# Mixture-of-experts stages with four input buffers, a two-tile tail, and waits moved to their users

### What does this kernel compute?

```python
def ffn(hidden, w_router, w1_stack, w2_stack, ws1, ws2):     # hidden = layernorm(x)
    probs = softmax(x @ w_router.T)                          # 8 experts
    weight, idx = top_k(probs, 2); weight /= sum(weight)
    inter = square(relu(binned @ w1_stack[e].T))             # the tokens of expert e
    moe[token] += (inter @ w2_stack[e].T) * weight
    shared = square(relu(x @ ws1.T)) @ ws2.T                 # for every token, 512 wide
    return shared + moe
x = x + 0.5 * ffn(layernorm(x)); x = x + attention(layernorm(x)); x = x + 0.5 * ffn(layernorm(x))
```

### What was edited?

The expert steps get four input buffers in `wide` in place of two, their loads may run three steps ahead, and `goes_to` stands first in VectorE's step. The tail works in sixteen units of two tiles with four buffers. GpSimd takes the subtraction that makes `hl` for groups 6 and 7 (`rest`). The blanket waits ahead of the expert loop go to the instruction that needs each. The rows of groups 6 and 7 for the tail are normalized into another third of `wide`, the first of them now near the end of the expert loop. In the first part, VectorE normalizes the second group in place of ScalarE.

```diff
+    XS, YS, PART = 4, 4, 2
+    PARTS_Y = TILES // PART
     def ring(m):
-        return m % RING if m < GROUPS else RING - 1
+        return m % RING if m < GROUPS else 0
...
-        def e_rows(par):
-            return wide[:, par * 2 * RW:(par + 1) * 2 * RW]
+        def e_rows(e):
+            return wide[:, e % XS * 2 * RW:(e % XS + 1) * 2 * RW]
...
-        def y_rows(g):
-            ap = y_even[:, :] if g % 2 == 0 else wide[:, 0:TOP * GT * D]
-            return ap.rearrange("p (j n d) -> p j n d", j=TOP, n=GT)
+        def y_rows(u):
+            b, width = u % YS, TOP * PART * D
+            ap = y_low[:, b * width:(b + 1) * width] if b < YS // 2 else wide[:, XW2 + (b - YS // 2) * width:XW2 + (b - YS // 2 + 1) * width]
+            return ap.rearrange("p (j n d) -> p j n d", j=TOP, n=PART)
...
@@ tensor
-                if not first:
-                    pe.wait_ge(kept[0], 16 * 4)
-                pe.wait_ge(table_ready, 1)
-                pe.wait_ge(xl_ready, CB * GROUPS)
-                pe.wait_ge(out_added, 2 * EARLY)
                 for e in range(-2, STEPS + 1):
                     turn_in(e + 2)
                     widen(e + 1)
                     turn_hidden(e)
                     narrow(e - 1)
+                transposes(GROUPS)
+                for f in range(FSB):
+                    up(EARLY, f)
+                transposes(GROUPS + 1)
                 pe.wait_ge(e_out, STEPS)
                 for q in range(EARLY, GROUPS):
-                    transposes(q + 2)
-                    if q > EARLY:
-                        for f in range(FSB):
-                            down(q - 1, f)
-                    for f in range(FSB):
-                        up(q, f)
-                for f in range(FSB):
-                    down(GROUPS - 1, f)
+                    for f in range(FSB):
+                        down(q, f)
+                    if q == EARLY:
+                        for f in range(FSB):
+                            up(GROUPS - 1, f)
...
@@ scalar
                 normal(0)
                 high(0)
-                normal(1)
+                normal(2)
                 copy_logits(0)
                 high(1)
-                normal(2)
...
-                normal(GROUPS)
-                act.wait_ge(out_ready, 2 * EARLY)
-                for i in range(2):
-                    act.wait_ge(moved[i], 16 * TOP * GT * len(range(i, GROUPS, RING)))
                 for e in range(-2, STEPS + 1):
                     high_in(e + 2)
+                    if e == STEPS - 1:
+                        normal(GROUPS)
                     relu_step(e + 1)
                     high_step(e)
                     result(e - 1)
                 high(GROUPS)
+                normal(GROUPS + 1)
                 for f in range(FSB):
                     relu(EARLY, f)
                     if f:
                         high_hidden(EARLY, f - 1)
                 high_hidden(EARLY, FSB - 1)
-                normal(GROUPS + 1)
-                scale(0)
                 high(GROUPS + 1)
-                scale(1)
+                for u in range(FSB):
+                    scale(u)
                 for f in range(FSB):
                     relu(GROUPS - 1, f)
                     if f:
                         high_hidden(GROUPS - 1, f - 1)
-                        scale(1 + f)
+                    scale(FSB + f)
                 high_hidden(GROUPS - 1, FSB - 1)
-                for g in range(FSB + 1, GROUPS):
-                    scale(g)
+                for u in range(2 * FSB, PARTS_Y):
+                    scale(u)
...
@@ vector
+                normal(1)
                 low(0)
                 low(1)
...
                 for e in range(-2, STEPS + 1):
+                    goes_to(e + 2)
                     low_in(e + 2)
                     square_step(e + 1)
                     rest_step(e)
-                    goes_to(e + 2)
...
                 for f in range(FSB):
                     square(EARLY, f)
-                    if f:
-                        rest(EARLY, f - 1)
-                rest(EARLY, FSB - 1)
+                low(GROUPS + 1)
                 v.wait_ge(gate_ready, 1)
                 mix(0)
-                low(GROUPS + 1)
                 mix(1)
                 add(EARLY)
+                mix(2)
+                mix(3)
+                moments(0)
+                moments(1)
                 for f in range(FSB):
                     square(GROUPS - 1, f)
-                    if f:
-                        rest(GROUPS - 1, f - 1)
-                        mix(1 + f)
-                    if f > 1:
-                        moments(f - 2)
+                    mix(FSB + f)
+                    moments(2 + f)
+                for u in range(2 * FSB, PARTS_Y):
+                    mix(u)
+                    moments(u - 2)
+                    if u == 2 * FSB + 1:
+                        add(GROUPS - 1)
...
@@ gpsimd
+                def rest(q, f):
+                    g.wait_ge(hh_ready, q * FSB + f + 1)
+                    g.tensor_tensor(hl[f][:, :], h[f][:, :], hh[f][:, :].bitcast(F32), ALU.subtract).then_inc(hl_ready, 1)
+                def sum_up(u):
+                    g.wait_ge(c_mixed, PART * (u + 1))
+                    g.wait_ge(out_added, 2 * (u * PART // GT + 1))
+                    xs = k["x"][:, u * PART * D:(u + 1) * PART * D].rearrange("p (n d) -> p n d", n=PART)
+                    g.tensor_tensor(xs, xs, y_rows(u)[:, 0, :, :], ALU.add).then_inc(c_added, 1)
+                for f in range(FSB):
+                    rest(EARLY, f)
+                for u in range(FSB):
+                    sum_up(u)
+                for f in range(FSB):
+                    rest(GROUPS - 1, f)
+                    sum_up(FSB + f)
+                for u in range(2 * FSB, PARTS_Y):
+                    sum_up(u)
...
@@ sync
                 for e in range(STEPS):
-                    need(sp, e_xT, e - 1)
-                    need(sp, e_index, e - 1)
+                    need(sp, e_xT, e - XS + 1)
+                    need(sp, e_index, e - XS + 1)
...
-                for q in range(GROUPS + 2):
-                    if q < GROUPS:
-                        need(sp, c_added, q - 1)
+                for u in range(PARTS_Y + YS):
+                    if u < PARTS_Y:
+                        need(sp, c_added, u - YS + 1)
                         for j in range(TOP):
-                            sp.dma_start(y_rows(q)[:, j, :, :], yv[:, j, q * GT:(q + 1) * GT, :]).then_inc(y_in[q % 2], 16)
+                            sp.dma_start(y_rows(u)[:, j, :, :], yv[:, j, u * PART:(u + 1) * PART, :]).then_inc(y_in[u % YS], 16)
```

More of the change, by code:

```diff
@@ L394, in ffn @@
         with ExitStack() as over:
-            y_even = sb(over, ph + "y_even", [P, TOP * GT * D])
+            y_low = sb(over, ph + "y_low", [P, YS // 2 * TOP * PART * D])
             h = [sb(over, f"{ph}h{i}", [P, GN]) for i in range(FSB)]
@@ L423, in ffn @@
         psX, psH = psT, [psL, psR]
+        xn_again = s("xn_again")
         xn_ready, xT_ready, xh_ready, xl_ready = s("xn_ready"), s("xT_ready"), s("xh_ready"), s("xl_ready")
@@ L433, in ffn @@
         moved = [s(f"moved{i}") for i in range(RING)]
-        e_in, e_stored = ([s(f"e_{n}{i}") for i in range(2)] for n in ("in", "stored"))
+        e_in, e_stored = [s(f"e_in{i}") for i in range(XS)], [s(f"e_stored{i}") for i in range(2)]
         e_xT, e_xh, e_xl, e_up, e_relu, e_h = (s("e_" + n) for n in ("xT", "xh", "xl", "up", "relu", "h"))
         e_hT, e_hh, e_hl, e_down, e_out, e_index = (s("e_" + n) for n in ("hT", "hh", "hl", "down", "out", "index"))
-        y_in = [s(f"y_in{i}") for i in range(2)]
+        y_in = [s(f"y_in{i}") for i in range(YS)]
         c_scaled, c_mixed, c_added, stored = s("c_scaled"), s("c_mixed"), s("c_added"), s("stored")
@@ L451, in xl, with e_tag @@
             return xhl[buf(m)][:, CB * GN:2 * CB * GN]
-        def e_rows(par):
-            return wide[:, par * 2 * RW:(par + 1) * 2 * RW]
-        def e_tag(par, which):
-            return e_rows(par).rearrange("p (i d) -> p i d", d=RW)[:, :, D + which]
+        def e_rows(e):
+            return wide[:, e % XS * 2 * RW:(e % XS + 1) * 2 * RW]
+        def e_tag(e, which):
+            return e_rows(e).rearrange("p (i d) -> p i d", d=RW)[:, :, D + which]
         def e_result(par):
-            return wide[:, XW2 + par * 2 * D:XW2 + (par + 1) * 2 * D]
+            return wide[:, 2 * XW2 + par * 2 * D:2 * XW2 + (par + 1) * 2 * D]
         def e_x(par):
@@ L468, in arrived @@
         def arrived(e):
[L469 removed]
+            return 32 * (e // XS + 1)
         def step_in(e):
             return 0 <= e < STEPS
[L474 to L476 removed]
+        def y_rows(u):
+            b, width = u % YS, TOP * PART * D
+            ap = y_low[:, b * width:(b + 1) * width] if b < YS // 2 else wide[:, XW2 + (b - YS // 2) * width:XW2 + (b - YS // 2 + 1) * width]
+            return ap.rearrange("p (j n d) -> p j n d", j=TOP, n=PART)
```

(106 more changed lines are left out.)

### Where does the old version spend its time?

How to read it: one execution, slowest core, us unless ns; L and a number is a source line. 1 busy time by engine, 2 the same in 40 slices (tenths; PEclk the granted TensorE clock), 3 DMA queues, 4 the chain that set the end, 5 groups by cost and what they waited for, 6 DMA issues and landing times. The chain is left out here.

```text
span 1379.8 us, 20696 instructions
## 1 busy us (share of the span) xinstructions
PE 1050.3 (76%) x5848; PEld 824.8 (60%) x5848; DVE 933.2 (68%) x1871; ACT 702.4 (51%) x1182; POOL 749.1 (54%) x629
## 2 busy tenths in 40 slices
PE   0079977888875479899998999977489968878872
PEld 0068867777764355555655565533378857777762
DVE  5955764444447339999999999999556744444463
ACT  0244524344454277877778776764335434444452
POOL 3635622333333258879898898895065503333423
PEclk9999988999987689999999999999689979999985
DMA  8282222333335000000000000000452223333256
GB/s 295 63 348 81 85 85 85 109 93 109 108 104 179 2 3 2 4 2 5 4 2 4 2 4 2 2 1 2 184 214 78 83 72 105 98 104 108 85 169 212
DMA packets 78443, 113.68 MB, mean 82 GB/s; under 512 B 17153, under 2 KB 66049, under 8 KB 76417
## 3 DMA queue, kind: packets, MB, share of 16 engines
q1 hardware_dynamic: 63184, 74.05, 16.5%
q0 software_dynamic: 13056, 35.80, 7.2%
q10 hardware_dynamic: 2096, 2.52, 0.5%
HBM read 58.50 MB, written 52.84 MB: 81 GB/s over the span
## 5 line engine op out<-in xcount | busy, mean ns | idle before, releaser
L1690 POOL TENSOR_TENSOR at_feat<-at_feat,at_p 128x1024 f32<-128x1024 f32 x132 | 251.3, 1908 | 57.1 <-DVE at_p L1631 39.5
L1284 PE MATMUL at_psS<-at_feat,at_tri 128*128 128x512 f32 x528 | 248.9, 597 | 15.5 <-DVE at_prod L1536 15.0
L1536 DVE TENSOR_TENSOR at_prod<-at_psS,at_qs 128x1024 f32<-128x1024 f32 x132 | 160.0, 1212 | 9.6 <-PE at_psS L1284 9.5
L1552 DVE TENSOR_REDUCE at_y<-at_prod 128x64 f32<-128x1024 f32 x132 | 159.6, 1209 | 0.1
L1284 PEld LDWEIGHTS at_psS<-at_feat,at_tri 128*128 128x128 f32 x528 | 94.3, 190 | 95.5 <-issue 92.9
L1124 POOL DMA_INDIRECT slots_y<-f2wide,f2index x72 | 69.9, 971 | 140.8 <-ACT f2wide L776 129.1
L1124 POOL DMA_INDIRECT slots_y<-f1wide,f1index x72 | 69.3, 962 | 136.8 <-ACT f1wide L776 124.7
L1700 POOL TENSOR_TENSOR at_turns<-at_kvs,theta_turns 128x1024 f32<-128x1024 f32 x66 | 130.6, 1981 | 8.8 <-ACT at_kvs L1440 8.8
L1409 ACT ACTIVATE at_psA<-at_turns 128x512 f32<-128x512 f32 x132 | 79.1, 599 | 78.8 <-DVE at_turns L1544 77.8
L1306 PE MATMUL at_psW<-wchi,at_xh 128*128 128x288 f32 x264 | 83.8, 317 | 34.2 <-ACT at_qs L1402 31.6
L1544 DVE SCALAR_TENSOR_TENSOR at_turns<-at_psA,at_turns 128x512 f32<-128x512 f32 x132 | 90.0, 681 | 13.3 <-ACT at_psA L1409 13.3
(11 more groups left out here) (414 smaller groups left out, 3063.0 us busy)
## 6 DMA issues: line engine op xcount, KB each, us to landing
f1wide<-slots_x SPq DMA_DIRECT2D x72, 129.0 KB, 2.1
f2wide<-slots_x SPq DMA_DIRECT2D x72, 129.0 KB, 2.1
x_all<-in_x SPq DMA_DIRECT2D x8, 512.0 KB, 12.5
f1y_even<-slots_y SPq DMA_DIRECT2D x8, 512.0 KB, 4.9
f1wide<-slots_y SPq DMA_DIRECT2D x8, 512.0 KB, 4.8
f2y_even<-slots_y SPq DMA_DIRECT2D x8, 512.0 KB, 5.2
f2wide<-slots_y SPq DMA_DIRECT2D x8, 512.0 KB, 5.8
out_x<-x_all SPq DMA_DIRECT2D x8, 512.0 KB, 6.5
```

The source lines that it names most:

```text
L1284: ins = pe.matmul(psS[j % 2][:, i * GN:(i + 1) * GN], tri1[:, :], feat[n % 2][:, j * PCOLS + i * GN:j * PCOLS + (i + 1) * GN], start=True, ...
L1536: v.tensor_tensor(shape(prod[j][:, :]), shape(psS[j % 2][:, :]), q.unsqueeze(2).to_broadcast([P, 2, REP, HM]), ALU.mult).then_inc(prod_don ...
L1552: v.tensor_reduce(y[n % 2][:, j * HM:(j + 1) * HM], prod[j][:, :].rearrange("p (c g m) -> p g c m", c=2, m=M), AX.XY, ALU.add).then_inc(su ...
L1690: g.tensor_tensor(f, f, w, ALU.mult).then_inc(v_ready, 1)
```

### What were the times without the change?

| what | value |
| --- | --- |
| median of three runs | 1384.69 us |
| profiled execution, its own time | 1381.56 us |
| its span | 1379.8 us |
| granted TensorE clock, mean | 0.923 |
| PE, busy | 1050.3 us (76%) |
| DVE, busy | 933.2 us (68%) |
| POOL, busy | 749.1 us (54%) |
| ACT, busy | 702.4 us (51%) |

### What happened to the run time?

Run time went down by 8.4%.

The changed kernel takes 1269.81 us (median of 4 runs, 1264.86 to 1272.85) against 1385.6 us for the kernel before, timed beside it: a ratio of 0.916, with a 95% interval of 0.9123 to 0.9198. That is 116 us less.

What follows compares the result with a forecast made beforehand. The prediction took a loop across engines through late loads, not TensorE alone, to bound the expert steps. Expert steps 54, tail 18 and start 4 us sum to 76 us: 1385 - 76 = 1309 us, between 1283 and 1340 us.

Steps and rivals of the forecast that it cites:

- A load that waits for the step two back binds the expert steps: Expert steps: a load waiting on the step two back made steps 4.9 us; four buffers and destinations first save 54 us.
- 2.98 us for a load to land: Expert steps: once issued, a load was taken to need 2.98 us to land.
- I allow 4.15 us a step: Expert steps: with the load loop no longer binding, 4.15 us a step, saving 27 us a stage, 54 us for both.
- the 4.03 us between the first products of two steps: Expert steps: spacing of two successive first products without a late input, set against a step of 4.9 us.
- The tail's total: Tail of both stages: half-size units and four buffers save 9 us a stage, 18 us for both.
- Three rounds of a buffer at 3 us less each: Tail: three of four buffer rounds gain 3 us each; the first starts no earlier, waiting for the last scatter.
- the 8.5 us forecast: Tail: one round of a buffer was to take 8.5 us instead of 11.6 us.
- GpSimd's four subtractions and the shorter handovers cancel: Tail: GpSimd's four added subtractions per group and the fewer copies behind each other were to about cancel.
- The start: Start of each stage: moving one group's normalization from ScalarE to VectorE gives about 2 us, 4 us in all.
- The waits moved to their users: Ahead of the expert loop: no new start opened, as the first load still waits for the last scatter to `slots_x`.
- The way to the other side: Expert steps stay at 4.9 us, each tail grows by 8 us: 1401 us; slower by over 1% had chance 0.02.

### Why the forecast had the right direction and too small a size

The main cause of the 116 us: the rows of an expert step came too late for TensorE's sequencer, and this cost twice, once as the wait for the load and once as the register loads that then stood in the open behind it. Either of two parts of the change removes it: the loads' longer lead, or the destinations taken first in VectorE's step. With only the loads held two steps behind again the changed kernel took 1271.2 us, with only the destinations taken last again 1269.0 us, with both at once 1362.5 us, against 1269.8 us for the change as it stands. So 91 to 93 us hang on this one loop, and it is enough to break it at one place. Most of the rest, 20 us, is the tail.

**"A load that waits for the step two back binds the expert steps" was right.** The steps went from 4.89 and 4.94 us to 3.74 and 3.75 us, and the loads left the chain that ended last. The forecast took its two measures together; either alone is enough. Its 2.98 us for a load to land was a slow one (the median is 2.1 us), but its sum did not use it.

**"I allow 4.15 us a step" is the step that failed.** It was measured as 3.75 us: 71 steps in both stages at 0.40 us each are 28 of the 37 us by which the forecast missed the change in the spans (112.7 against 76 us). The forecast took the 4.03 us between the first products of two steps, of which the second had no late input, for TensorE's own pace, and added 0.12 us without a reason. It had no term for register loads, and the 4.03 us hold some of them. The two products start at 1273.81 and 1277.84 us in the trace of the kernel before, and the turning of the second step at 1277.17 us:

```profile
1273.81 0.73 PE L578 MATMUL f2psU<-f2w1hi,f2xhl 128*128 x4 [0.84 <-ACT f2xhl L755]
...
1277.17 0.60 PE L593 MATMUL f2psT<-ident,f2wide 128*128 128x128 f32 x4
1277.84 0.74 PE L578 MATMUL f2psU<-f2w1hi,f2xhl 128*128 x4
```

From the first product to the next turning are 3.36 us, as in the changed kernel (3.35 to 3.41 us). From that turning to its product are 0.67 us, where the changed kernel mostly has 0.36 to 0.53, 0.43 in the rows below. These 0.24 us and the 0.12 us added are most of the 0.40 us a step.

```profile
1145.04 0.60 PE L600 MATMUL f2psT<-ident,f2wide 128*128 128x128 f32 x4
1145.47 0.74 PE L585 MATMUL f2psU<-f2w1hi,f2xhl 128*128 x4
```

What the register loads cost was measured: with the kernel before edited only so that the expert numbers are loaded ahead of the wait instead of behind it, a step fell from 4.9 to 4.3 us and the time from 1384.0 to 1338.4 us; with fixed experts, which need no registers at all, to 4.2 us and 1325.5 us. In both the loads were still late, 19 times in the second stage. Behind each late load of that stage the first product came 1.49 to 1.70 us after the start of the turning in the kernel before, and 0.41 to 0.42 us after it with the numbers loaded early, with one exception. So of the 1.17 us a step that the change saved, about 0.6 us went with the register loads alone, and the other 0.6 us, by difference, with the lateness of the load. The Trainium skill, page "Perfetto Trace Analysis", section "Sequencer Loop", has a sequencer push engine instructions into a queue and run control instructions itself; the traces agree, with 1.5 to 1.6 us from the first register load to the product in both kernels, hidden only where the sequencer is ahead.

**The clock gave a part of it, unforecast.** Of the old expert steps the granted clock was 0.97 and 0.96 of the full 2.4 GHz, with stretches of 20 us at 0.91 between others at 1.00; of the new it was 1.00. A mean of 0.96 over 176 us means about 14 us at 1.2 GHz, in which TensorE does 7 us of work, so this is at most 7 us of the second stage's 42. PE had idled in the old steps between its bursts, and does not in the new. The kernel with registers loaded early had 0.98 and 1.00, with late loads and all, so its gain holds a part of this too.

**The tail's total came out, its working only in part.** Three rounds of a buffer at 3 us less each were forecast, 9 us a stage, and nothing before the first sum. (A sum took 2.3 to 2.9 us, not 2.4 to 2.9 us as it was read, which changes nothing.) The traces have 9.6 and 10.5 us. In the second stage three rounds gained 7.7 us (35.9 us before, 28.2 after). The last one went from 11.6 to 8.4 us, near the 8.5 us forecast, but the middle one stayed at 11 us, and there the chain that ended last runs through VectorE's mixing and then GpSimd's sums, not through the loads. The first sum came 11.4 us after the last scatter instead of 14.6, and in the first stage 10.8 instead of 14.8, so the 3 to 4 us gained there made up for the rounds: that the total fits is in part luck. That GpSimd's four subtractions and the shorter handovers cancel was not tried by itself. A cost can be seen: two mixings on VectorE took 0.88 us while GpSimd was idle and 2.53 us while it summed and subtracted. The Trainium skill, page "SBUF — State Buffer", section "SBUF: two separate sides", has a GpSimd operation that reads SBUF and a VectorE operation with two SBUF inputs lock each other out of one pair of ports. These times agree.

**The start was given 4 us and gave 11.** The 4 us were for one normalization moved from ScalarE to VectorE, and the traces do not show them. From the first normalization to the first load of an expert step, where the move lies, it took 130.4 and 129.3 us before and 131.7 and 127.3 us after; over all runs it was 127.3 to 132.5 us with the move and 129.3 to 132.1 us without it. What gained is the filling of the expert steps, from that load to the first scatter: 22.4 and 25.0 us before, 19.0 and 18.0 us after, and again 22.4 and 23.6 us with both edits of the load loop undone. It runs in the same loop, for which the forecast had counted only the steps behind it. The waits moved to their users brought nothing: with them put back the kernel took 1268.2 us and filled in 18.9 and 17.9 us.

**The way to the other side did not come.** Result copies waiting for scatters two steps back were to hold a step at 4.9 us; in the changed kernel from 1078 to 1211 us TensorE's only wait is one of 2.0 us at the end, where ScalarE normalizes a group inside the loop. (The kernel before waited as long, 2.1 us, right behind its last step, for a result copy.) The tails grew shorter, not longer by 8 us. TensorE's one wait, in us in total, times and longest:

```profile
PE f2psO L585 <- ACT f2hh L783: 2.0, 1, 2.0
```

### What carries over to other kernels?

Add up an engine's own pieces from the busiest steps of the trace (here 0.44 + 1.43 + 0.44 + 1.41 = 3.72 us, with 3.75 us measured) before taking a spacing between two of its instructions for its pace; the spacing can hold its sequencer's work as well. Where a sequencer waits in order, put its register loads ahead of the wait, not behind it: here that one edit took 46 us off the kernel before. And when two measures loosen the same loop, try each alone; one may be enough. Here the order of VectorE's work alone was, so two of the four buffers may be free again; a kernel with two was not run.

### What did the runs show of the hardware?

- Two register loads of TensorE's sequencer (0.30 us each, 0.15 us of register work behind each) stand 1.5 to 1.6 us ahead of the first product that uses them. They left no idle time on PE where they started 1.1 us ahead of the turning, 0.15 us where they started 0.9 us ahead, and 0.85 us where they started with it.
- A wait that the profile puts down to ScalarE (`f2psU` for `f2xhl`, 18.2 us in 21 waits in the second stage) was none: it went when the register loads went, with nothing changed on ScalarE.
- Granted clock in the expert steps: 0.96 and 0.97 with PE 81 to 82% busy, 1.00 with PE 97 to 98% busy, and also 1.00 with PE 88% busy (fixed experts, 130 of 147 us). With the registers loaded early it was 0.98 with PE 88% and 1.00 with 85% busy, so in these rows the clock does not follow the busy share.
